# Two relational graph-convolution passes with their rounds of ten steps cut into four chunks, one bank and one signal each

**Trace summary.** The page is one execution under the profiler, slowest core; times in us unless marked ns, Lnnn a source line. Parts: engine busy times, 40 slices in busy tenths (PEclk is TensorE's granted clock), DMA queues, the critical chain, the costliest instruction groups (busy, mean ns, idle before and its releaser), DMA issues. The chain is left out here.

```text
span 12440.2 us, 279497 instructions
## 1 busy us (share of the span) xinstructions
PE 9048.1 (73%) x59599; PEld 8249.3 (66%) x59600; DVE 7863.1 (63%) x17429; ACT 2068.7 (17%) x5956; POOL 9009.4 (72%) x9486
## 2 busy tenths in 40 slices
PE   5566667777777766666777777766777777778777
PEld 4566567777777766666777777765666666666666
DVE  2555546666666655554777777764767767666677
ACT  2000000000000000000000000014444444444442
POOL 0677777777777577777777777757777777777776
PEclk6777878888888888888888888888999889998898
DMA  3666545555555433344555555547888888888887
GB/s 70 134 136 135 111 80 112 112 112 113 111 112 113 98 80 81 80 81 86 115 114 114 115 115 115 114 111 189 240 230 239 237 236 236 234 236 233 234 238 207
DMA packets 1433475, 1823.01 MB, mean 147 GB/s; under 512 B 379591, under 2 KB 998431, under 8 KB 1426692
## 3 DMA queue, kind: packets, MB, share of 16 engines
q1 hardware_dynamic: 910830, 881.77, 26.4%
q0 software_dynamic: 300000, 634.20, 25.8%
q10 hardware_dynamic: 222113, 300.75, 7.7%
HBM read 1355.30 MB, written 458.67 MB: 146 GB/s over the span
## 5 line engine op out<-in xcount | busy, mean ns | idle before, releaser
L700 POOL DMA_INDIRECT p_g<-htab,p_i x6250 | 5930.3, 949 | 1976.1 <-issue 1902.0
L919 PE MATMUL p_pg<-p_g,p_oh 128*120 x33600 | 4884.5, 311 | 1711.8 <-ACTq L726 1143.9
L919 PEld LDWEIGHTS p_pg<-p_g,p_oh 128*120 128x120 f32 x33600 | 4646.3, 216 | 1909.4 <-issue 1892.9
L1293 POOL DMA_INDIRECT a_g<-xlw,a_i x3125 | 2985.9, 955 | 1043.5 <-issue 887.0
L797 DVE SCALAR_TENSOR_TENSOR p_oh<-key,qbase,p_cols 128x600 f32<-128x600 f32 x3370 | 2815.4, 836 | 13.3 <-issue 2.9
L853 DVE SCALAR_TENSOR_TENSOR p_acc<-p_acc,cont,p_pg 120x129 f32<-120x129 f32 x3360 | 1168.2, 348 | 2425.0 <-PE p_pg L919 2131.6
L717 ACT ACTIVATE p_i<-src_i 128x5 int32 (+1 forms) x1240 | 258.2, 208 | 7584.0 <-DMA p_g<-htab,p_i 6645.3
L1766 PE MATMUL a_px<-a_g,ident 128*128 x1450 | 730.8, 589 | 760.8 <-SPq L1348 672.4
L1755 PE MATMUL a_pg<-a_v,a_into 128*128 128x132 f32 x7000 | 985.6, 291 | 116.6 <-issue 42.2
L1755 PEld LDWEIGHTS a_pg<-a_v,a_into 128*128 128x128 f32 x7000 | 914.1, 204 | 133.7 <-issue 95.6
L1766 PEld LDWEIGHTS a_px<-a_g,ident 128*128 128x128 f32 x1450 | 241.5, 209 | 839.7 <-issue 839.0
(11 more groups left out here) (233 smaller groups left out, 7401.7 us busy)
## 6 DMA issues: line engine op xcount, KB each, us to landing
a_xj<-xjw ACTq DMA_DIRECT2D x725, 330.0 KB
xjw<-a_g SPq DMA_DIRECT2D x625, 330.0 KB
partial<-p_acc SPq DMA_DIRECT2D x3360, 60.5 KB
a_dst<-in_dst_dram SPq DMA_DIRECT2D x625, 320.0 KB
p_s<-partial SPq DMA_DIRECT2D x2100, 60.5 KB
p_g<-htab,p_i POOLq DMA_INDIRECT x6250
a_g<-xlw,a_i POOLq DMA_INDIRECT x3125
a_xr<-xrw ACTq DMA_DIRECT2D x728, 66.0 KB
```

The costliest lines, as they stand in the source:

```text
L700: pool.indirect_dma_start(gath[:, (k * G + q) * W:(k * G + q + 1) * W], None, table, bass.IndirectOffsetOnAxis(ap=stage[k][:, q:q + 1], ax ...
L919: last = t.matmul(pg[bank(c, k)], onehot[b][:, q * KW:(q + 1) * KW], gath[:, ds(to + q * W, W1)], start=(q == 0), stop=(q == G - 1))
L1293: pool.indirect_dma_start(gbuf[k][:, q * W:(q + 1) * W], None, xlw, bass.IndirectOffsetOnAxis(ap=stage[k][:, q:q + 1], axis=0)).then_inc(s ...
```

**Starting point.**

| what | before |
|---|---|
| median of 3 runs | 12438.2 us (12434.6 to 12441.47) |
| profiled execution, its own time | 12441.97 us |
| its span | 12440.2 us |
| PE, DVE, POOL busy | 73%, 63%, 72% of the span |
| mean granted TensorE clock | 0.856 of full speed |
| POOL gathers of the two relational passes (L700) | 6250, 949 ns of busy time each |
| step matmuls (L919) | 33,600, 4884.5 us busy, 1711.8 us idle before them |
| one-hots (L797) | 3370, 836 ns each |
| running sums (L853) | 3360, 348 ns each, 2425.0 us idle before them |

**Computes.**

```python
def _rgcn_layer(x, src, dst, edge_type, w_rel, root, bias):
    N = x.shape[0]
    seg = dst * NUM_REL + edge_type
    xs = x[src]
    sums = jax.ops.segment_sum(xs, seg, num_segments=N * NUM_REL)
    cnt = jax.ops.segment_sum(jnp.ones(seg.shape, x.dtype), seg, num_segments=N * NUM_REL)
    mean = (sums / jnp.maximum(cnt, 1.0)[:, None]).reshape(N, NUM_REL, -1)
    return jnp.einsum('nrd,rdo->no', mean, w_rel) + x @ root + bias
...
edge_type = jnp.argmax(msg[:, NODE_EMB_DIM:-NODE_EMB_DIM], axis=1).astype(jnp.int32)
h = jax.nn.relu(_rgcn_layer(x, src, dst, edge_type, w_rel1, root1, b1))
return _rgcn_layer(h, src, dst, edge_type, w_rel2, root2, b2)
...
h = jnp.maximum(_layernorm(x, axis=-1), 0.0)
x = x + _L0_gnn_ref(h, node_vec, edge_weight, edge_attr_42, ...)
h = jnp.maximum(_layernorm(x, axis=-1), 0.0)
x = x + _L1_gnn_ref(h, edge_index, ...)   # graph attention
```

**Patch.** A round's ten steps are cut into chunks of 3, 2, 3 and 2. The products of one chunk lie side by side in one PSUM bank, TensorE signals once at the chunk's end, and waits once at its start for the bank. VectorE adds a chunk's sums, then makes the one-hots of the round after, with ten one-hot buffers in place of five. The tile work is done once a round on TensorE (after the fourth step) and in a few places on VectorE, and each hand-over to another engine is taken up a round later: the tile lags grow from 1, 2 and 3 rounds to 1 through 5 (6 for the attention's inputs), and `LATE` from 5 to 7. A gather slot is let go when its last sum is added, and no longer when its last product is made. The keys are written over the destinations (`dst_f` is gone), with the edge type shifted to -4.5 to 4.5, so that the second pass wins the destination back by rounding.

```diff
-QLOOK = 5
+QLOOK = 10
...
-BANKS = 4
...
-LATE = 5
+CHUNKS = ((0, 3), (3, 2), (5, 3), (8, 2))
+PEEL = 8
+MID = 4.5
+WHOLE = 12582912.0
+LATE = 7
...
-                nc.vector.scalar_tensor_tensor(key_f[:, ds(c * CH, CH)], dst_f[:, ds(c * CH, CH)], float(NREL), self.pk[:, 0:CH],
+                nc.vector.scalar_tensor_tensor(key_f[:, ds(c * CH, CH)], key_f[:, ds(c * CH, CH)], float(NREL), self.pk[:, 0:CH],
...
-                pg = [psum(st, f"{name}_pg{k}", [P, 512])[0:KW, 0:W1] for k in range(BANKS)]
-                pr = psum(st, f"{name}_pr", [P, 512])
-                pT = [psum(st, f"{name}_pt{k}", [P, 512]) for k in range(2)]
-                po = pT[1][0:TN, 0:D]
+                bank = [psum(st, f"{name}_pg{k}", [P, 512]) for k in range(4)]
+                pg = [bank[b][0:KW, m * W:m * W + W1] for b, (_, n) in enumerate(CHUNKS) for m in range(n)]
+                pr = bank[1][:, 2 * W:2 * W + TN]
+                po = bank[1][0:TN, 2 * W + TN:2 * W + TN + D]
+                pT = [psum(st, f"{name}_pt{k}", [P, 512]) for k in range(3)]
...
                         def release(m, k, upto):
-                            gate(act, "act", (s_pe, count_q(upto)))
+                            gate(act, "act", (s_acc, count_q(upto)))
...
-                            for k in range(UN):
+                            for b, (k0, n) in enumerate(CHUNKS):
                                 if steps_on:
...
+                                    dve.wait_ge(s_pe, len(CHUNKS) * i + (b + 1))
+                                    for k in range(k0, k0 + n):
+                                        s = UN * i + k
+                                        if not (peel and k == 0):
+                                            dve.wait_ge(s_acc, s)
+                                        if not peel:
+                                            gate(dve, "dve", (s_st[k], 16 * i))
+                                        v.scalar_tensor_tensor(acc[k][:, :], acc[(k - 1) % ALOOK][:, :], cont[0:KW, ds(s, 1)], pg[k],
+                                                               ALU.mult, ALU.add).then_inc(s_acc, 1)
+                                if b == 1:
+                                    if (chunk or relations) and c == 0 and not (isinstance(j, int) and j == 0):
+                                        rels.key(dve, j - 1, j + 1)
+                                    products(j, c)
+                                    then.products(dve, j, c)
+                                if steps_on:
+                                    for k in range(k0, k0 + n):
+                                        match(UN * i + k + QLOOK, k, count(groups[k]))
+                                if chunk:
+                                    for step in ((0,), (1,), (2, 3), (4,))[b]:
+                                        rels.part(dve, j, c, step)
+                                if b == 0:
+                                    scaled(j, c)
+                                then.dve(dve, j, c, b)
...
                             for k in range(UN):
+                                b, k0, n = chunk_at(k)
                                 if steps_on:
-                                    s, b = UN * i + k, k % QLOOK
+                                    s = UN * i + k
                                     gp1, to = count(packed[k]), within(packed[k] >> 10, (QSLOTS - 1) * G * W)
                                     pe.wait_ge(s_oh, s + 1)
                                     pe.wait_ge(s_here, gp1)
-                                    if not (peel and k < BANKS):
-                                        pe.wait_ge(s_acc, s - (BANKS - 1))
+                                    if k == k0 and not peel:
+                                        pe.wait_ge(s_acc, s + (n - UN))
                                     for q in range(G):
-                                        last = t.matmul(pg[bank(c, k)], onehot[b][:, q * KW:(q + 1) * KW], gath[:, ds(to + q * W, W1)],
+                                        last = t.matmul(pg[k], onehot[k][:, q * KW:(q + 1) * KW], gath[:, ds(to + q * W, W1)],
                                                         start=(q == 0), stop=(q == G - 1))
-                                    last.then_inc(s_pe, 1)
-                                if chunk and c == 1 and k == 7:
-                                    rels.turn(pe, j)
-                                mean(j, c, k)
-                                then.pe(pe, j, c, k)
+                                    if k == k0 + n - 1:
+                                        last.then_inc(s_pe, 1)
+                                if k == 3:
+                                    if (chunk or relations) and c == 0 and not (isinstance(j, int) and j == 0):
+                                        rels.turn(pe, j - 1)
+                                    then.pe(pe, j, c)
+                                    mean(j, c)
...
+                        def products(j, c):
+
                             n, odd, half, here, later = tile_at(j, c, 2)
...
+                            if here:
+                                dve.wait_ge(s_t, n + 1)
+                                if not isinstance(n, int) or n >= 1:
+                                    dve.wait_ge(s_m, n)
+                                for m in range(3):
+                                    width = 4 * TN if m < 2 else 2 * TN
+                                    last = v.tensor_copy(St[:, m * 4 * TN:m * 4 * TN + width], pT[m][:, 0:width])
+                                last.then_inc(s_cpy, 1)
+                            n, odd, half, here, later = tile_at(j, c, 3)
...
                                 dve.wait_ge(s_m, n + 1)
                                 to = A_all[0:TN, ds(n * D, D)]
                                 v.tensor_tensor(to, to, po, ALU.add).then_inc(s_add, 1)
```

More of the change, by code:

```diff
@@ L96 @@
 assert E == TILES * P and TILES == GROUPS * G and GROUPS == ROUNDS * SLOTS and TILES == CH * CT
-assert 2 * UN % BANKS == 0 and BANKS < QLOOK
 assert GROUPS < QPACK and PTOP < 2 ** 24
 assert UN * READ_AT >= GROUPS - 1 + ALOOK and UN == ALOOK and QROUNDS == READ_AT + QT - 1 and QT == NB * BT
-assert (QROUNDS - READ_AT - 6) % 2 == 0 and GROUPS % QSLOTS == FREED and QSLOTS == 2 * FREED
+assert (QROUNDS - READ_AT - PEEL) % 2 == 0 and UN == QLOOK and sum(n for _, n in CHUNKS) == UN and GROUPS % QSLOTS == FREED and QSLOTS == 2 * FREED
 assert NT == OUTS * OB and 3 * OB * D <= SLOTS * GW
@@ L269, in prologue @@
                 falling = sbuf(st, "falling", [CH, NREL], BF16)
-                row = [key_f[0:1, k * GROUPS:(k + 1) * GROUPS] for k in range(4)]
+                ends = sbuf(st, "ends", [1, 5 * GROUPS])
+                row = [ends[0:1, k * GROUPS:(k + 1) * GROUPS] for k in range(4)]
                 last_i, last_w, last_t, lastw = row[0].bitcast(I32), row[1].bitcast(I32), row[2].bitcast(I32), row[3]
                 finq, fint = cont[0:1, 0:GROUPS], cont[0:1, GROUPS:2 * GROUPS]
-                done_q, done_t = key_f[0:1, 4 * GROUPS:5 * GROUPS].bitcast(I32), sbuf(st, "done_t", [1, GROUPS], I32)
+                done_q, done_t = ends[0:1, 4 * GROUPS:5 * GROUPS].bitcast(I32), sbuf(st, "done_t", [1, GROUPS], I32)
                 gnum = qbase[0:1, 0:GROUPS]
@@ L552, in _ @@
                             if b == 2:
-                                early_out(dst_f, 0)
+                                early_out(key_f, 0)
                             if b == 3:
@@ L627, in at_round, with chunk_at @@
             return 2 * j + c
-        def bank(c, k):
-            return (UN * (c % 2) + k) % BANKS
+        def chunk_at(k):
+            b, = [b for b, (k0, n) in enumerate(CHUNKS) if k0 <= k < k0 + n]
+            return b, CHUNKS[b][0], CHUNKS[b][1]
         def tile_at(j, c, lag):
@@ L642, in all_rounds @@
         def all_rounds(eng, first, body):
-            for c in range(2):
-                body(0, c, first, True)
-            with eng.Fori(1, 23) as j:
+            for j in range(2):
                 for c in range(2):
                     body(j, c, first, True)
-            with eng.Fori(0, (READ_AT - 46) // 2) as j:
-                for c in range(46, 48):
+            with eng.Fori(2, 23) as j:
+                for c in range(2):
+                    body(j, c, first, True)
+            for c in range(2):
+                body(23, c, False, False, relations=first)
+            with eng.Fori(0, (READ_AT - 48) // 2) as j:
+                for c in range(48, 50):
                     body(j, c, False, False)
-            for c in range(READ_AT, READ_AT + 6):
+            for c in range(READ_AT, READ_AT + PEEL):
                 body(0, c, False, False)
-            with eng.Fori(0, (QROUNDS - READ_AT - 6) // 2) as j:
-                for c in range(READ_AT + 6, READ_AT + 8):
+            with eng.Fori(0, (QROUNDS - READ_AT - PEEL) // 2) as j:
+                for c in range(READ_AT + PEEL, READ_AT + PEEL + 2):
                     body(j, c, False, False)
```

(176 more changed lines are left out.)

54 lines of the change are left out of this document (21 added, 33 removed).

**Effect.** Change in run time: +1.8%.

| | before | after |
|---|---|---|
| median of 8 runs | 12439.34 us (12431.01 to 12441.47) | 12663.04 us (12659.81 to 12669.33) |
| ratio | 1 | 1.0182, 95% interval 1.0171 to 1.0193 |
| span of the profiled execution | 12440.2 us | 12639.3 us |
| TensorE's mean granted clock | 0.856 | 0.855 |

The change made the kernel 224 us slower. The mean granted clock is the same, so the time did not come from there. TensorE and GpSimd were busy a little less (9048.1 to 8962.3 us, 9009.4 to 8975.7), VectorE 111 us more (7863.1 to 7974.3); most of the time is in the waits. The profiled execution of the kernel after took 12641.14 us, less than any of the 8 timed ones, so the two traces are 199.1 us apart and not 224.

The account below looks back on a forecast made before the run. GpSimd's gathers were taken to bound both relational passes, 3906 us each. In the gaps, 13 to 17 us less against 10 to 20 us more came close to nothing, giving 12433 us, range 12405 to 12462.

Parts of the forecast that it names:

- GpSimd sets the pace with one gather per 1.25 us, in work that the change leaves as it is.: Both relational passes: 3125 gathers fix 3906 us per pass, or 23.25 us for each of 168 rounds.
- What the change makes cheaper is done in time that TensorE and VectorE have to spare.: Relational passes: cheaper hand-overs between TensorE and VectorE save nothing there; only GpSimd's gaps of 69.08 and 90.2 us can change.
- The steps after the last gather get shorter by 8 to 12 us in the first pass and about 5 in the second.: From a pass's last gather to its last sum: chunks shorten gather-free steps, about 41.6 us before in the first pass.
- The late rounds cost 5 to 10 us more per pass.: After a pass's last sum: more tiles in flight and two added rounds lengthen the stretch, 27.5 us before between the passes.
- The strongest way to be slower: a slot freed a chunk late leaves GpSimd waiting, and rounds get 1 us longer.: Relational passes: 336 rounds at 24.25 us in place of 23.25 give about 12774 us; any slower result had chance 0.12.

**Why the prediction was wrong.**

The main cause is VectorE's instruction fetch. In the second pass VectorE runs a loop of two rounds; in the changed kernel it came to lie, by its place in the compiled program, over four blocks of 8,192 bytes of instructions in place of three, and was fetched anew in every turn: five packets on the instruction queue, and after the loop's branch VectorE stood for 3.04 us in place of 0.24 (means from 6200 to 8200 us). With 64 idle instructions ahead of the loop, and nothing else changed, it stood for 0.23 us and the kernel took 12490.39 us; with 128, a whole block, 3.05 us and 12660.51; the kernel before, moved in the same way onto four blocks, went from 12420.98 to 12632.83 us. Some 170 us of the loss are this (12660.51 less 12490.39): counted from branch to branch, two rounds took 51.4 us, and 47.9 with the 64 instructions, and 48 turns of the loop make some 168 us of the difference. It needs nothing of what the diff changes in the work: it is where the loop came to lie.

The second cause is in the diff. VectorE adds the sums of a chunk one after the other, before it makes the one-hots, and each waits 0.26 us for the one before it. With the 64 idle instructions two rounds still took 47.9 us, against 47.0 in the kernel before in the same stretch, and 48 turns make some 43 us of that. With the one-hots between the sums of three of the four chunks again, two rounds took 46.8 us, and the kernel came from 0.61% to 0.12% above the one before, about 53 us less (69.4 against 16.4 us above the runs of before on the same chip). That the order costs this is shown; that the waits of 0.26 us are all of it is not.

Point by point:

- "GpSimd sets the pace with one gather per 1.25 us, in work that the change leaves as it is." That was right for the kernel before, and after it for the first pass: 801 gathers in 1000 us. As a forecast for the second pass it failed: 735 in 1000 us.
- "What the change makes cheaper is done in time that TensorE and VectorE have to spare." This is the step that failed. It was concluded from GpSimd's few waits (4.0 us for slots in the whole run), which show that it is never held up, and not how near the others are. In the second pass they were near: from 6500 to 8240 us of the kernel before, TensorE waited 17.5 us for gathered groups and about 400 us for VectorE, and VectorE 154.9 us for TensorE. Those waits were hand-overs between the two and no time to spare: a pause longer by some 2.7 us in each turn of the loop, with nothing else changed, made two rounds of that kernel 4.2 us longer (47.0 to 51.2; why by more than the pause was not tried), and VectorE still waited for TensorE in it. The prediction put the cost of VectorE's new order at nothing, and had no term for where its loop would lie.
- "The steps after the last gather get shorter by 8 to 12 us in the first pass and about 5 in the second." The first pass gained 8.7 us (41.6 to 32.9). The second lost 46.8 (45.3 to 92.1): at the last gather 40 sums were still to come, where it had been 20. With the 64 idle instructions and the one-hots between the sums it gained 4.0 us (45.3 to 41.3), about as forecast.
- "The late rounds cost 5 to 10 us more per pass." They cost 12.2 us (27.5 to 39.7) and 7.6 us (44.9 to 52.5). The mechanism was right and the first size a little low.
- "The strongest way to be slower: a slot freed a chunk late leaves GpSimd waiting, and rounds get 1 us longer." GpSimd did wait for slots, 200.0 us, 192.4 of them in the second pass, and because VectorE as a whole was late. With the slots still freed by the sum, but with the 64 idle instructions and the one-hots between the sums, those waits were 11.0 us and the time 12430.46 us, against 12414.1 for the kernel before.

The two traces, 199.1 us apart, show where the time went: from the second pass's first gather to its last 157.0 us more, in the gap ahead of the attention pass 54.4, between the passes 3.5 and in the prologue 7.2, less 14.0 in the gathers of the first pass and 9.0 in the attention pass. The last two are not explained; the attention pass took from 4097.8 to 4106.8 us in the six traces. What is left of the loss with the 64 idle instructions and the one-hots between the sums, 16 us, is open: against the trace of the kernel before the prologue is 6.1 us longer and the two gaps 8.8 and 4.1, but that trace is from another chip and is itself 4.6 us longer in all.

On instruction fetch, the Trainium skill (Runtime: NRT & Kernel Launch, Instruction fetch mechanics) says that a taken branch to code outside the window that is held forces a fetch before execution goes on. The trace agrees: 3.0 us from the branch to the next instruction where such packets come, 0.2 us where none do. The same section gives two blocks of 16 KiB, 256 instructions each, for an engine like VectorE. By that the changed loop, which begins at 90 in such a block and ends at 391, would lie over two and be held. The measurement differs: packets of 8,192 bytes, and loops over three such blocks held, over four not.

**What to carry to other kernels.**

An engine that never waits is the pace only as far as the others keep up: before calling their time spare, look at what they wait for. Where they wait for each other and hardly for the engine that sets the pace, as TensorE and VectorE did in this second pass, a few microseconds more per turn can be paid in full, as they were here. Where a loop's first instruction waits for "issue", look at the instruction queue in that stretch: packets in a steady loop came here with a loop that was fetched anew, and idle instructions ahead of it (64 here, half a block) tell whether its place is the cause. Dependent sums in a row paid 0.26 us each here; other work of the same engine between them took most of those waits away (107.5 to 19.4 us).

**What was not expected of the hardware.**

- Whether a loop of about 300 VectorE instructions is fetched anew depends on where it begins: 301 instructions from 26 and 316 from 16 in a block of 128 were held (no packets in 2000 us), 301 from 90 and 316 from 90 were not (195 packets). The places are those of the compiled program; that the chip's blocks begin where the program does was not measured by itself, but all six kernels that were run agree with it.
- Four blocks, yet five packets per iteration; why five was not tried.
- Three of the packets fall into the pause itself (from 7055 to 7063 us); the other two come while the loop runs (one from 7063 to 7086, one from 7086 to 7107) and come with no pause of over 1 us.
